# Another staging buffer for the trigonometric tables, and another order of making them, in a long-convolution and ternary-FFN layer

**Profiler page.** One profiled execution on the slowest core, in us unless ns is written; L12 is line 12 of the kernel. 1 busy time (PEld: TensorE's weight loads), 2 busy tenths in 40 slices (PEclk: granted clock), 3 DMA queues, 4 the chain that ended last, 5 costly groups with the idle time before them and its releaser, 6 DMA issues.

```text
span 3084.3 us, 19505 instructions; the slowest of 8 cores (3067.8 to 3084.3 us)
## 1 busy us (share of the span) xinstructions
PE 1397.7 (45%) x4270; PEld 441.2 (14%) x4270; DVE 1601.1 (52%) x1675; ACT 786.9 (26%) x1164; POOL 71.2 (2%) x128
## 2 busy tenths in 40 slices
PE   2666666666766600000034455544444554444453
PEld 0122121222222100000001111111111111111110
DVE  3223434343343434556025667776666676666665
ACT  0010111111111000000004444444444444444442
POOL 0000000000000011101000000000000000000000
PEclk9877787787877755555556677666677766667775
DMA  4400000000000045778930001100100111010001
GB/s 88 164 14 0 11 21 11 21 11 11 21 11 14 7 131 181 222 268 277 180 58 12 24 20 24 28 21 24 25 24 20 25 24 25 24 24 24 19 23 28
DMA packets 203437, 166.44 MB, mean 54 GB/s; under 512 B 173625, under 2 KB 178490, under 8 KB 199227
## 3 DMA queue, kind: packets, MB, share of 16 engines
q1 hardware_dynamic: 186716, 82.34, 10.6%
q0 software_dynamic: 16608, 82.85, 8.6%
HBM read 100.09 MB, written 29.36 MB: 42 GB/s over the span
## 4 chain that ended last, share of the span: by engine, by line
DVE 43%; issue 12%; PEldq 12%; DMA 11%; SPq 8%; ACT 7%; PEld 3%; DVEq 2%; ACTq 1%; POOLq 0%
DVE g2s L889 14%; PEldq L175 12%; DMA wqf<-w 7%; DVE Pb L663 5%; SPq L1017 5%; ACT d2s L882 3%; DVE f2s L879 3%; DVE xq2o L895 3%; DVE d2s L892 2%; SPq L844 2%; DVE wqb L811 1%; DVEq L175 1%; DVE st_mu L517 1%; SPq L837 1%; DMA xp<-sc_xp 1%
## 5 line engine op out<-in xcount | busy, mean ns | idle before, releaser
L987 PE MATMUL pj<-wq1T,xq1T 128*128 128x512 bf16 x1024 | 401.1, 537 | 644.5 <-DMA xq1T<-xq 336.5
L889 DVE SCALAR_TENSOR_TENSOR g2s<-d2s,g2s 128x1024 bf16<-128x1024 bf16 x352 | 431.4, 1225 | 43.0 <-issue 1.4
L1026 PE MATMUL yc<-wq2T,xq2Tc 128*128 128x512 bf16 x1024 | 295.7, 426 | 139.0 <-DMA xq2Tc<-xq2o 124.8
L987 PEld LDWEIGHTS pj<-wq1T,xq1T 128*128 128x128 bf16 x1024 | 115.3, 121 | 934.4 <-issue 907.6
L882 ACT ACTIVATE d2s<-f2s 128x1024 bf16<-128x1024 bf16 x64 | 67.6, 1056 | 369.7 <-DVEq L175 369.7
L941 ACT ACTIVATE t<-xp 128x1024 f32<-128x1024 bf16 x16 | 16.9, 1056 | 531.1 <-PEq L175 474.2
L1026 PEld LDWEIGHTS yc<-wq2T,xq2Tc 128*128 128x128 bf16 x1024 | 105.1, 104 | 326.5 <-issue 254.9
L605 PE MATMUL pj<-Wg,xnT 128*128 128x512 bf16 x288 | 111.4, 556 | 73.1 <-DVEq L175 73.1
L605 PE MATMUL yc<-Wg,xnT 128*128 128x512 bf16 x576 | 136.7, 380 | 2.9
L672 PE MATMUL pj<-Pb,s_winv 128*128 128x512 bf16 x198 | 98.3, 565 | 84.8 <-DVEq L175 84.8
L522 ACT ACTIVATE st_mu<-st_mu 128x1 f32<-128x1 f32 x34 | 6.9, 203 | 491.1 <-DVEq L175 491.1
(11 more groups left out here) (181 smaller groups left out, 2058.8 us busy)
## 6 DMA issues: line engine op xcount, KB each, us to landing
wqf<-w POOLq DMA_DIRECT2D x64, 512.0 KB, 4.0
wqf<-w POOLq DMA_DIRECT2D x16, 2048.0 KB, 10.9
wf<-W_in SPq DMA_DIRECT2D x8, 1536.0 KB, 6.6
xr<-x_own POOLq DMA_DIRECT2D x16, 512.0 KB, 4.2
sc_wq<-wqb SPq DMA_DIRECT2D x32, 256.0 KB, 2.1
sc_wq<-wqb SPq DMA_DIRECT2D x8, 1024.0 KB, 5.1
xq2Tc<-xq2o SPq DMA_TRANSPOSE x512, 2.3
out<-outb SPq DMA_DIRECT2D x16, 512.0 KB, 2.8
```

The lines of the kernel that those rows point to most:

```text
L889: tn = sch.op("vector", (lambda lv: lambda e: e.scalar_tensor_tensor(gbuf[:, 0:width], dbuf[:, 0:width], 0.5 + lv, gbuf[:, 0:width], OP.is ...
L987: (lambda ss, dc, h: lambda e: e.matmul(pshalf("pj", h), xq1T[:, dc * 128:(dc + 1) * 128], wq1T[dc][:, ss * 1024 + h * 512: ss * 1024 + (h ...
L1026: (lambda k, q, oc, kb: lambda e: e.matmul(pshalf("yc1", oc), xq2Tc[kb][:, q * 128:(q + 1) * 128], wq2Tc[k * 8 + q][:, oc * 512:(oc + 1) * ...
```

**Starting point.**

| what | value |
|---|---|
| median of 3 runs | 3086.38 us (3084.11 to 3086.57) |
| the profiled execution: its own time | 3085.8 us |
| its span, slowest core (core 1) | 3084.3 us |
| spans of the eight cores | 3067.8 to 3084.3 us |
| mean granted TensorE clock, by core | 0.689 to 0.692 of full speed |
| busy: TensorE matmul / VectorE / ScalarE / GpSimd | 1397.7 / 1601.1 / 786.9 / 71.2 us |
| chain that ended last, by engine | VectorE 43%, issue 12%, TensorE weight-load queue 12%, DMA 11% |

**Task.**

```python
# x: (4, 4096, 1024) f32; everything below is one layer
# attention block: gated long convolution, kernel size 128, order 2
xn   = layernorm(x, gamma, beta)
proj = (xn @ W_in + b_in).reshape(B, T, 3, 1024)
y = proj[:, :, 0].transpose(0, 2, 1)
for i, kern in enumerate((k0, k1)):            # kern: (1, 1024, 128)
    y = fft_conv(y, kern, T) * proj[:, :, i + 1].transpose(0, 2, 1)
y = x + (y.transpose(0, 2, 1) @ W_out + b_out)
x = layernorm(x + y)
# FFN block: two linear layers with 8-bit activations and ternary weights
h = bitlinear(x, norm1_w, w1)                  # w1: 4096 x 1024
h = act_scale * relu(h) ** 2 + act_bias
x = layernorm(x + bitlinear(h, norm2_w, w2))   # w2: 1024 x 4096
```

**Modification.** The three tables `mc`, `mi` and `mb` are made first instead of last. All ten are made in `wf32[1]` instead of `wf32[0]`. The load of the first convolution kernel into `wf32[0]` no longer depends on the last table; the second piece of `W_in`, the first that is written into `wf32[1]`, gets that dependency in addition to the one it had.

```diff
-_TRIG_NAMES = ("wf1a", "wf1b", "wf2a", "wf2b", "winv1", "nwinv1", "winv2",
-               "mc", "mi", "mb")
+_TRIG_NAMES = ("mc", "mi", "mb", "wf1a", "wf1b", "wf2a", "wf2b",
+               "winv1", "nwinv1", "winv2")
...
-    stage = wf32[0]
+    stage = wf32[1]
...
         tok_kload = sch.op("sync", (lambda kd: lambda e: e.dma_start(
             out=wf32[0][:, 0:8 * KS].rearrange("p (c k) -> p c k", c=8),
             in_=kd.rearrange("(c p) k -> p c k", p=128)))(kd),
-            (F("wf32_0"),) if ki else (prev_gen,), "DS")
+            (F("wf32_0"),) if ki else (), "DS")
...
         tok_wdma = sch.op("sync", (lambda c, buf: lambda e: e.dma_start(
             out=wf32[buf][:], in_=W_in[c * 128:(c + 1) * 128, :]))(c, buf),
-            prev_wdma[buf] + ((tok_k[1],) if c < 2 else ()), "DS")
+            prev_wdma[buf] + ((tok_k[1],) if c < 2 else ())
+            + ((prev_gen,) if c == 1 else ()), "DS")
```

**After the run.** New time over old: 0.9985, so close to no change.

| what | before | after |
|---|---|---|
| median of 34 runs each | 3088.36 us | 3084.08 us |
| ratio after to before | | 0.9985, 95% interval 0.9977 to 0.9992 |
| profiled execution, span of the slowest core | 3084.3 us | 3082.7 us |
| busy PE / DVE / ACT | 1397.7 / 1601.1 / 786.9 us | 1406.0 / 1600.4 / 786.9 us |

A forecast was written before the change was run, and what follows sets the result against it. The set-up was taken as a serial chain of waits through the first convolution kernel's load; issuing that load earlier moves the whole program, 3086.4 - 3.8 = 3082.6 us, with a range of 3078 to 3087 us.

The forecast's parts named there:

- The load goes out 3.8 us earlier: Set-up: freed from the last table, the first convolution kernel's load is issued at about 43.3 us, 3.8 us earlier.
- The load takes as long as before: Set-up: the first convolution kernel's load again needs 4.52 us and lands at 47.8 us, after the last table is made.
- VectorE is free when the transposes end: Set-up: with the last table made, VectorE is free for the copy; transposes start near 48.0 instead of 51.85 us.
- The new dependency of the second `W_in` load is void: Set-up: both first `W_in` loads still wait for the sixth kernel table, the first going out at 89.37 us.
- The whole program moves by what the set-up saves: Everything behind the set-up, on all eight cores, follows its chain, so the whole program moves by 3.8 us.
- The clock could turn it round: Long TensorE-paced stages: a lower granted clock costs up to 14 us, giving about 3093 us; chance of slower 0.07.

**Why the prediction was right.**

The main cause of the result is one removed wait: the load of the first convolution kernel no longer waits for the last table, which the other staging buffer makes possible. With only that wait put back, and the new order of the tables and their new buffer kept, the kernel took 0.9997 (0.9988 to 1.0005) of the time before, against 0.9985 (0.9977 to 0.9992) for the whole change. The time measured, 3084.1 us against 3088.4 us, is 4.6 us less by the ratio, where 3.8 us were forecast. The forecast time, 3082.6 us, started from 3086.4 us, the median of three runs; over 34 runs the kernel before took 3088.4 us, and that, not the mechanism, is why 3084.1 us lies above the forecast.

- **The load goes out 3.8 us earlier.** Right: the first convolution kernel's load is issued at 42.67 instead of 46.54 us in the mean of the eight cores, 3.87 us earlier. Freed from the last table it still has a place in SyncE's list, behind three small loads, and that place set the new time.
- **The load takes as long as before.** The one term that was mis-sized: it was taken as the 4.52 us of the slowest core before, unchanged, and it grew from 4.09 to 4.66 us in the mean of the cores. Only 3.30 of the 3.87 us reached TensorE. With the wait put back the load took 4.07 us again, so the 0.57 us go with the earlier issue, right behind three small loads and within about 2 us of the two 64 KB loads of the last table; whether any of those is the reason was not tried.
- **VectorE is free when the transposes end.** Right: the last table's final multiply starts at 46.15 us, the copy behind the transposes at 52.01 us. Those 5.9 us are also why the second half of the change, the tables `mc`, `mi` and `mb` first, brings nothing that shows. With the old order put back the copy started at 52.09 us and the set-up ended at 149.23 us, for 52.01 and 149.50. By the slowest core's time this was not resolved on its own (0.9994, 0.9984 to 1.0004), but the mean of the eight cores' spans was 4.6 us lower than before (3.1 to 6.0) with the old order too; in a pair of kernels with a still earlier load the two orders gave 0.9972 and 0.9976.
- **The new dependency of the second `W_in` load is void.** Right: the first `W_in` load goes out at 84.09 us, long after the last table at 46.15 us.
- **The whole program moves by what the set-up saves.** The end of the set-up moved by 3.1 us, and the time by 2.5 to 7.1 us. Five further kernels that moved the end of the set-up, and one that hardly did, carry this. The set-up's end is the mean of the eight cores in one profiled execution of each kernel; the last column is the mean of the eight cores' spans over all runs, its interval worked out by resampling the runs; for the change itself the spans of the kernel before are not on record:

| what was changed against the changed kernel | set-up's end against before | time against before (95%) | mean of the eight spans against before (95%) |
|---|---|---|---|
| wait for the last table put back | -0.3 us | -0.9 us (-3.7 to +1.5) | -1.1 us (-2.0 to -0.3) |
| nothing (the change itself) | -3.1 us | -4.6 us (-7.1 to -2.5) | |
| old order of the tables | -3.4 us | -1.9 us (-4.9 to +1.2) | -4.6 us (-6.0 to -3.1) |
| load issued near 9 us | -5.7 us | -6.2 us (-9.0 to -3.7) | -5.6 us (-7.0 to -4.0) |
| load issued near 34 us | -7.6 us | -8.6 us (-12.1 to -4.9) | -7.0 us (-8.5 to -5.6) |
| load near 34 us, old order | -7.9 us | -7.4 us (-10.5 to -4.6) | -8.6 us (-10.1 to -7.0) |
| first kernel's pass made twice | +14.8 us | +18.2 us (+13.3 to +23.2) | +16.4 us (+14.6 to +18.6) |

Every interval, of the times and of the mean spans, holds the shift of the set-up's end, from -7.9 to +14.8 us. So the difference between 3.1 and 4.6 us needs no cause of its own: it is within what the runs scatter, and that the time came within 1 us of the forecast 3.8 is finer than these runs can show.

- **The clock could turn it round.** The forecast gave a lower granted clock in the long stages up to 14 us and about 3093 us; its own sum, 3082.6 and 14, gives 3096.6. It did not show: the median fell, the granted clock over all runs and cores was 0.689 to 0.690 in each of the seven kernels, and in none did the time leave the line that the set-up sets. It does blur single executions: in the profiled one four cores had a granted clock of 0.682 to 0.686 where they had 0.690 to 0.692 before, and their last store came 2.4 us later than before, although their set-up had ended 2.4 us earlier.

The Trainium skill, "TensorE: Matmul & The Clock Gate", section "What's actually happening", gives the engine's clock two states, 1.2 and 2.4 GHz. The trace agrees: in the kernel after, core 4, the four records of one table's transform in f32, 128x512 each, took 1.96 us at a granted clock of 1.00:

```profile
80.00:85.00 5.00, 1.96 (x4) 0.68 (x4) 1.76 (x2) 0.00 (x0) 0.00 (x0) 1.00 0.00 0
```

In the kernel before, core 1, they took 3.75 us at 0.50 (75 to 80 us), 1.9 times as long. (The columns are window, length, busy us and count of TensorE's matmuls, its weight loads, VectorE, ScalarE and GpSimd, then granted clock, DMA share, GB/s.) Which of the six transforms fall on the lower level differs from core to core, and one pass took from 16.5 to 18.6 us by core, before and after alike. That is a part of the spread of single cores, and a reason to read all eight.

**What to carry to other kernels.**

In a serial set-up, look for the transfer that waits only for a buffer's other user, and price the gain by the next thing that holds it, its place in the issuing queue, and not by the wait that disappears. Reordering the producers gains nothing while all of them are done before the first consumer's other input arrives. A load can also be issued too early: among the large loads of the start it took 14.7 to 16.5 us instead of 4 to 5 and held up the table made from the loads behind it, and the set-up ended 5.7 us earlier than before, against 7.6 us with the same load issued in the first quiet stretch. (By time, 6.2 against 8.6 us, the two are not told apart.)

**What the runs showed of the hardware.**

The granted clock in the records of this kernel can't be trusted for its first matmuls. In the kernel before, core 1, the four records of one table's transform took 3.75 us in a window with a clock of 1.00, and as long in one with 0.50 (the columns are window, length, busy us and count of TensorE's matmuls, its weight loads, VectorE, ScalarE and GpSimd, then granted clock, DMA share, GB/s):

```profile
57.00:62.00 5.00, 3.75 (x4) 1.18 (x4) 0.95 (x2) 0.00 (x0) 0.00 (x0) 1.00 0.42 107
...
75.00:80.00 5.00, 3.75 (x4) 1.18 (x4) 1.01 (x1) 0.00 (x0) 0.00 (x0) 0.50 0.00 0
```

By their duration the first ones ran at the lower level too, 3.75 us where the same records took 1.95 us at 68 us; the column first shows it in the windows after 70 us. For such a stretch the mean duration of equal matmuls is the better clock.

The same 512 KB load, in pieces of 512 bytes, took 4.09 us when SyncE had issued nothing in the 4 us ahead of it, and 4.66 us right behind three small loads and two of 64 KB (means of eight cores); the reason stays open.
